# Routing tables made per eight token tiles, and the shared experts moved into the first expert stage

## The chip, the cores and the metric

The kernel runs on one core of one Trainium2 chip. The metric is device time in microseconds (us) for one execution. TensorE (PE) multiplies matrices, with its weight loads shown apart (PEld); VectorE (DVE), ScalarE (ACT) and GpSimd (POOL) work on tiles; SyncE (SP) issues most DMAs. The engines run their own instruction streams in order and meet only at semaphores.

## The reference

The input `x` has 32 batches of 128 tokens with 128 features, so 4096 tokens; `ctx` has 77 context rows per batch. The reference applies four blocks one after the other, each with a layernorm of `x` ahead, a tanh gate, and a residual:

```
x = x + tanh(g_xattn[0]) * L0_xattn(layernorm(x), ctx, ctx)   # 16 heads, l2-normalised q and k, no softmax,
                                                              # then its own layernorm and a GELU MLP
x = x + tanh(g_ffn[0])   * L0_ffn(layernorm(x))               # 64 experts, 8 per token, plus shared experts
x = x + tanh(g_xattn[1]) * L1_xattn(layernorm(x), ctx, ctx)   # sigmoid attention
x = x + tanh(g_ffn[1])   * L1_ffn(layernorm(x))               # 16 experts, 4 per token
```

The change is in the second block. Its routing and its experts:

```
scores = sigmoid(x @ gate_w.T); choice = scores + gate_bias
grp = choice.reshape(T, 8, 8)                       # 8 groups of 8 experts
group_scores = sum(top_k(grp, 2)); keep the 4 best groups, others to 0
topk_idx = top_k(masked, 8); w = 2.5 * scores[topk_idx] / sum
out = sum over the 8 experts of w * silu(x @ Wg.T) * (x @ Wu.T) @ Wd.T
      + silu(x @ Sg.T) * (x @ Su.T) @ Sd.T          # shared: 176 = 2 * 88 inner features
```

## The kernel before, in words

A tile is one batch of 128 tokens; a group is four tiles. The 32 tiles are two halves of 16 (`c` is 0 or 1). The order of stages is: attention of half 0, MLP and routing of half 0 (`ffn`, on VectorE `mlp`), attention of half 1, MLP and routing of half 1, experts of half 0, experts of half 1, and the second layer, which streams all groups. The order within every engine's stream is written out by hand.

**Attention**, per tile: VectorE normalises the tile and its context (`z`, `vn`), TensorE transposes them (`T`) and makes q and k; ScalarE squares them and takes roots; VectorE sums the squares and scales (`queries`, `keys`); TensorE transposes the queries (`qT`, line 1806), multiplies keys with values (`p`), and then with the heads' joint weights (`g`) and the queries (`o`). On VectorE, `body(b)` does z of tile b+2, the output `y` of tile b-2, the `residual` of tile b, and queries, vn and keys of tile b+1. Most bodies of a half are a loop of the engine with a register.

**Routing of a half** runs in these steps. `tile_stats` and `routed_z` give the normalised rows XR (on VectorE); `rows` and `logits` transpose them and multiply by the gate (TensorE), `scores` takes the sigmoid (ScalarE). `choose(c, h, parts)` finds the eight experts of each token for the eight tiles of part h, in nine pieces (0 to 8), and ends in counts; `ranks` and `total` turn these into each token's rank at its expert with triangular matmuls (TensorE; ScalarE copies them out). `slot_counts` or `counts_a`/`counts_b`, `positions` or `positions_of`, and `rows_of_positions` make the row in the sorted list to which each token goes (VectorE). GpSimd then scatters the rows by these positions, one indirect DMA for each of a tile's eight experts, 128 DMAs per half, and a small table of slots (`slot_table`, `table_of_both`) tells TensorE which expert a block of sorted rows belongs to.

In half 0 all 16 tiles are routed at once: VectorE makes `choose` of both parts, then counts, positions, rows and table for 16 tiles (lines 1544 to 1562, 1628 to 1652), all ahead of the queries of tile 16; GpSimd scatters beside the tile loop of half 1, paced by its matmuls (`attention_pace`). In half 1, part 0 is routed ahead of the first expert stage, part 1 within it: pieces 0 to 8 of `choose` at steps 0 to 8, ranks at step 10, counts, positions and rows at steps 12 to 17. A token of part 1 gets a place in a second list behind that of part 0, by a threshold.

**Shared experts**: groups 0 to 3 are computed in the MLP stage of half 0, around the start of attention, each with four up matmuls and 16 down (`shared_up`, `shared_down`, `shared_h`, `shared_x`); groups 4 to 7 in the first expert stage, from step 20 on, five steps for a group (`shared_step`, `shared`).

**Expert stages**: 48 steps for each half. A step transposes a block of 4 slots of 128 sorted rows, multiplies by gate and up weights (`gu`), transposes the product (`hT`) and multiplies by the down weights (`down`); VectorE makes the product `h` and the weighted output `y_out`. SyncE loads blocks and stores results. Its first load of a half waits until all scatters of that half have landed (`p_sc`, line 852), and in half 0 also until the MLP is done (line 862). After the last scatter GpSimd goes on to gathers.

Of the kernel before, what the change touches and what calls it, by code (L numbers as in the profile page):

```python
# [30 lines left out]
U32 = mybir.dt.uint32  # L31
# [6 lines left out]
B = 32  # L38
# [24 lines left out]
R_LN1G, R_LN1B, R_BO, R_B2, R_BV, R_GBIAS, R_GB1, R_END = 0, 128, 256, 384, 512, 640, 704, 720  # L63

# [31 lines left out]
def build(nc, a):  # L96
    one = lambda i: bass.ds(i, 1)
    ctx = ExitStack()
    with ctx:
# [3 lines left out]
        def sem(name):  # L103
# [25 lines left out]
        SGW = sb("SGW", [P, 4, EI])  # L129
        SDW = sb("SDW", [EI, 2, D])  # L130
# [11 lines left out]
        BSX = sb("BSX", [P, 2, TC, 6])  # L142
        STX = sb("STX", [P, 3, 2, TC])
# [12 lines left out]
        QT, GB = (QTA, RT5[:, 3072:4096]), (GBA, RT5[:, 2048:3072])  # L156
        ZC, VN = RT5[0:NC_CTX, 1024:1024 + D], RT5[0:NC_CTX, 1152:1152 + D]
        QNT, KNT = RT5[:, 1280:1280 + D], RT5[:, 1408:1408 + NC_CTX]
# [6 lines left out]
        SIL = A1[0:EI, 2560:3072]  # L165
        SHH = [ZT[0:EI, :], A1[0:EI, 6656:7168]]
        SIL2, SHH2 = ([A1[0:EI, i + 2048 * u:i + 1024 + 2048 * u].rearrange("p (c n) -> p c n", c=2) for u in range(2)]
                      for i in (3072, 4096))

# [74 lines left out]
        NRK = 3  # L244
# [26 lines left out]

        def shared_step(c, k):
            n = k - SHARED
            return (n // 5 + GC, n % 5) if c == 0 and 0 <= n < 5 * GC else None
# [18 lines left out]
        SHARED = 20  # L293
        RANKS_AT, TOTAL_AT = 10, 11
# [159 lines left out]
        def layer2_dve(dve, S, bn, stats, add_rows, add_to_x):  # L454
# [133 lines left out]
            def stream():  # L588
                dve.wait_ge(ld_l, 16 * 12)
# [51 lines left out]
        def layer2_pe(pe):  # L641
# [12 lines left out]
            def weights():  # L654
                pe.wait_ge(ld_l, 16 * 12)
# [136 lines left out]
        def _(sp):  # L792
# [18 lines left out]
            sp.dma_start(SGW[:, :, :], a["sgu"]).then_inc(ld_r, 16)  # L811
# [37 lines left out]
            for c in range(CHUNKS):  # L849
# [11 lines left out]
                if c == 0:  # L861
                    sp.wait_ge(m_x, B // G + 1)
# [55 lines left out]
        def _(pool):  # L918
# [20 lines left out]
            def scatter(c):  # L939
                pool.wait_ge(t_rw, c + 1)  # L940
                pool.wait_ge(zeroed, 16 * CHUNKS)
                lo, _ = chunk_tiles(c)
                for t in range(TC):
                    b = lo + t

                    if c and t == 2 * G:
                        pool.wait_ge(t_rw, CHUNKS + 1)
                    if t == 1 + 2 * G * c:
# [3 lines left out]
                    if t == 3 + 2 * G * c:  # L952
                        pool.wait_ge(t_ted, 16 * (c + 1))
                        pool.dma_start(TER[0:1, c * SLOTS:(c + 1) * SLOTS], te_d[c:c + 1, :]).then_inc(t_ter, 16)
                    for k in range(TOPK):
# [5 lines left out]
                        ).then_inc(p_sc[t % 2], 16)  # L961
# [1166 lines left out]
```

## Time and profile before

| quantity | value |
|---|---|
| median of 3 runs | 1161.27 us (1157.53 to 1162.96) |
| the profiled execution, its own time | 1160.4 us |
| its span, first to last instruction | 1158.4 us |
| mean granted TensorE clock | 0.962 |
| busy: PE, PEld, DVE | 1050.1 (91%), 803.0 (69%), 860.1 us (74%) |
| busy: ACT, POOL | 619.2 (53%), 509.6 us (44%) |
| chain that ended last | PE 67%, DVE 22%, issue 4%, ACT 3%, DMA 2% |

The times of the rows below are microseconds from the start of the span of that one profiled execution. A matmul on 32-bit data stands as two instructions. The granted clock is 1.00 at 2.4 GHz.

### The profile page before, as it was taken

The numbers are of one execution on the slowest core, as the hardware profiler recorded it, in microseconds if no ns is written. First come the engines' busy times: TensorE is split into PE (matmuls) and PEld (weight loads), VectorE is DVE, ScalarE is ACT, GpSimd is POOL, SyncE is SP. The second block draws the span as 40 slices with busy tenths as digits, with TensorE's granted clock in tenths as the row PEclk, the third lists the DMA queues.
The fourth block names the chain that finished last, engine by engine and source line by source line (L and its number), as shares of the span: only waits on it lengthen the run. The fifth ranks groups of instructions, "written<-read, shape, count | busy, mean of one in ns | idle before, by whom it ended". The sixth has DMA issues, their size and how long they took to land.

```text
span 1158.4 us, 21632 instructions
## 1 busy us (share of the span) xinstructions
PE 1050.1 (91%) x6903; PEld 803.0 (69%) x6903; DVE 860.1 (74%) x2866; ACT 619.2 (53%) x1080; POOL 509.6 (44%) x520
## 2 busy tenths in 40 slices
PE   4999998967799998969999969998989998999998
PEld 2556665644456666659988969997976666766776
DVE  4988887687888886678765435878785988979743
ACT  2556654434456664535544434554537666756775
POOL 0000000000577777006777777777736777771000
PEclk9999999988899999979999988999989999989999
DMA  9999300000011112415666656775654555454231
GB/s 268 317 283 304 136 1 1 1 1 1 31 49 54 53 53 64 92 55 186 221 196 207 223 195 193 222 219 180 211 172 169 194 185 168 146 209 172 120 134 71
DMA packets 106148, 166.70 MB, mean 144 GB/s; under 512 B 13663, under 2 KB 64855, under 8 KB 101401
## 3 DMA queue, kind: packets, MB, share of 16 engines
q1 hardware_dynamic: 89534, 131.79, 34.8%
q0 software_dynamic: 16512, 33.59, 9.5%
q8 instruction: 59, 0.97, 0.4%
q14 instruction: 43, 0.35, 0.1%
HBM read 95.86 MB, written 69.47 MB: 143 GB/s over the span
## 4 chain that ended last, share of the span: by engine, by line
PE 67%; DVE 22%; issue 4%; ACT 3%; DMA 2%; POOL 0%; SPq 0%; DVEq 0%; ACTq 0%
PE PS L1987 8%; PE PS L727 6%; PE PS L2006 6%; PE PS L715 6%; PE PS L1831 5%; PE PS L1821 4%; PE PS L1798 4%; PE PS L1814 4%; PE PS L1793 4%; PE PS L1979 3%; PE PS L1996 3%; PE PS L1806 2%; PE PS L1891 2%; DVE sb_A L552 2%; PE PS L1884 2%
## 5 line engine op out<-in xcount | busy, mean ns | idle before, releaser
L958 POOL DMA_INDIRECT sorted_rows<-sb_XR,sb_POS x256 | 248.6, 971 | 437.3 <-PE PS L1806 298.0
L977 POOL DMA_INDIRECT sb_Y<-sorted_out,sb_POS x256 | 258.5, 1010 | 101.7 <-issue 65.2
L727 PEld LDWEIGHTS PS<-sb_RT,sb_A 128*128 128x128 f32 x1024 | 132.5, 192 | 76.3 <-issue 45.8
L727 PE MATMUL PS<-sb_RT,sb_A 128*128 128x128 f32 x1024 | 137.8, 278 | 8.1 <-DVE sb_A L552 7.9
L1987 PE MATMUL PS<-sb_WGU,sb_A 128*128 x768 | 133.5, 317 | 0.0
L1690 DVE TENSOR_TENSOR sb_A<-PS,sb_A 128x512 f32<-128x512 f32 x96 | 66.3, 691 | 75.2 <-PE PS L2006 72.6
L552 DVE SCALAR_TENSOR_TENSOR sb_A<-sb_A,sb_RW 128x512 f32<-128x512 f32 x124 | 85.1, 689 | 46.2 <-ACT sb_A L403 44.3
L2006 PE MATMUL PS<-sb_RW,sb_A 88*128 x768 | 105.4, 281 | 13.9 <-DVE sb_A L1690 13.8
L1987 PEld LDWEIGHTS PS<-sb_WGU,sb_A 128*128 128x128 f32 x768 | 117.9, 193 | 0.0
L715 PE MATMUL PS<-sb_WGU,sb_RT 128*128 128x512 f32 x224 | 116.2, 600 | 0.0
L403 ACT ACTIVATE sb_A<-sb_A 128x512 f32<-128x512 f32 x128 | 91.6, 716 | 41.3 <-DVE sb_A L552 41.3
L2006 PEld LDWEIGHTS PS<-sb_RW,sb_A 88*128 88x128 f32 x768 | 98.9, 196 | 17.5 <-issue 17.4
L397 ACT ACTIVATE sb_A<-PS,sb_A 128x512 f32<-128x512 f32 x128 | 87.2, 682 | 41.0 <-PE PS L715 40.6
L1136 ACT ACTIVATE sb_A<-PS 128x512 f32<-128x512 f32 x96 | 57.3, 597 | 76.7 <-PE PS L1979 76.3
L1292 DVE TENSOR_REDUCE sb_N<-sb_A 128x16 f32<-128x1024 f32 x64 | 77.6, 1212 | 10.4 <-ACT sb_A L1010 10.4
L1297 DVE TENSOR_TENSOR sb_A<-PS,sb_RN 128x1024 f32<-128x1024 f32 x64 | 78.2, 1222 | 2.2
L1023 ACT ACTIVATE sb_A<-PS 128x1024 f32<-128x1024 f32 x48 | 49.1, 1023 | 52.0 <-PE PS L1814 31.1
L1821 PEld LDWEIGHTS PS<-sb_AW,sb_A 128*64 128x64 f32 x1024 | 55.2, 137 | 28.5 <-ACT sb_A L1023 24.7
L1979 PE MATMUL PS<-sb_CON,sb_A 128*128 128x128 f32 x384 | 60.0, 281 | 10.0 <-issue 8.5
L1793 PE MATMUL PS<-sb_AW,sb_RT 128*128 128x512 f32 x128 | 63.6, 622 | 2.6 <-ACT sb_RT L1004 2.6
L1821 PE MATMUL PS<-sb_AW,sb_A 128*64 128x128 f32 x1024 | 63.0, 276 | 2.2 <-ACT sb_A L1023 2.2
L1798 PE MATMUL PS<-sb_AW,sb_RT 128*77 128x512 f32 x128 | 61.7, 604 | 0.0
(327 smaller groups left out, 1913.5 us busy)
## 6 DMA issues: line engine op xcount, KB each, us to landing
sb_RW<-routing SPq DMA_DIRECT2D x31, 1024.0 KB, 5.1
sorted_rows<-sb_RT SPq DMA_DIRECT2D x2, 12288.0 KB, 77.6
sb_A<-sorted_rows SPq DMA_DIRECT2D x96, 256.0 KB
sorted_out<-sb_A SPq DMA_DIRECT2D x96, 256.0 KB
sb_WGU<-in_wgu SPq DMA_DIRECT2D x1, 5664.0 KB, 61.9
sorted_rows<-sb_XR,sb_POS POOLq DMA_INDIRECT x256
sb_Y<-sorted_out,sb_POS POOLq DMA_INDIRECT x256
sb_RW<-in_wd SPq DMA_DIRECT2D x1, 2816.0 KB
```

The source lines that it names most:

```text
L403: nc.scalar.activation(SG[j % 2], HM[j % 4], ACT.Silu, scale=-ALPHA, bias=CAP[:, E1:E1 + 1]).then_inc(l_sg, 1)
L552: v.scalar_tensor_tensor(SX[k % 4], SG[k % 2], (LIMIT + 1.0) / ALPHA, weights, ALU.mult, ALU.mult).then_inc(l_sx, 1)
L715: mm(bank(j % 4), W1E[:, j % E1, :], tt(j // E1), start=True, stop=True).then_inc(l_h, 1)
L727: ins = mm(PS[:, 4 + g % 2, t * D:(t + 1) * D], SX[k % 4][:, t * P:(t + 1) * P], W2E[:, e, :], start=False, stop=(e == E1 - 1 and t == G - 1))
L958: pool.indirect_dma_start(out=xs[c], in_=XR[:, t, :], in_offset=None, out_offset=bass.IndirectOffsetOnAxis(ap=POS[:, b * TOPK + k:b * TOPK ...
L977: pool.indirect_dma_start(out=GBUF[r][:, k * D:(k + 1) * D], out_offset=None, in_=ys[c], in_offset=bass.IndirectOffsetOnAxis(ap=POS[:, b * ...
L1793: ins = mm(PS[:, 1 + j, :], QNT, WQ[:, 512 * j:512 * (j + 1)], start=True, stop=True)
L1798: ins = mm(PS[0:NC_CTX, 3 + j, :], KNT, WK[:, 512 * j:512 * (j + 1)], start=True, stop=True)
L1821: ins = mm(PS[r:r + DH, 5 + h // 8, (h // 2 % 4) * D:(h // 2 % 4 + 1) * D], PB[:, h * DH:(h + 1) * DH], WH[:, h, :], start=True, stop=True)
L1979: ins = nc.tensor.transpose(PS[:, 0, t * P:(t + 1) * P], XB[i % 4][:, t, :], ID)
L1987: ins = mm(gu_bank[i % 2][:, t, 0:1 + 2 * EI], EXT[i % 2][:, t * P:(t + 1) * P], WGU[:, e[t], :], start=True, stop=True)
L2006: ins = mm(PS[:, 6, t * D:(t + 1) * D], EHT[i % 2][:, t * P:(t + 1) * P], WD[:, e[t], :], start=True, stop=True)
```

## The change

Half 0 is now routed like half 1, in two parts of eight tiles. Only counts, positions and rows of part 0 stand ahead of the tile loop of half 1, and behind the queries and keys of tile 16; the logits' sigmoid and pieces 5 to 8 of `choose` stand ahead of these. The rest of part 1 goes into the bodies of tiles 2 to 13 of the loop on VectorE, with ranks and total on TensorE in tiles 8 and 9; that loop is written out. The scatters of tiles 8 to 15 wait for their own positions. In half 1, part 0's pieces 5 to 8, counts, positions and rows go into the first expert stage's steps -1 to 5, the rows, logits and `choose` of part 1 to steps 6 to 20, its ranks to step 22 and its tables to steps 24 to 33. All eight groups of shared experts stand in that stage, four steps for a group, with the 176 inner features cut 128 + 48 instead of 88 + 88, so that three matmuls do for four. The first expert load waits for the last MLP matmul (`m_o`) instead of its residual (`m_x`). In attention, `residual` and `vn` each lose an instruction (a shift `SHIFT` is added in `y`; `vn` reads `ZC`). Some buffers move.

```diff
-        SHARED = 20
-        RANKS_AT, TOTAL_AT = 10, 11
+        RANKS_A, TOTAL_A, COUNTS_A = 1, 2, 3
+        ROWS_AT, LOGITS_AT, CHOOSE_AT = (8, 9), 10, 12
+        RANKS_AT, TOTAL_AT = 22, 23
+        SHARED_AT = [*range(4, 8), *range(12, 20), *range(24, 44)]
+        T_RANKS, T_TOTAL = 8, 9
...
@@ sync
                 if c == 0:
-                    sp.wait_ge(m_x, B // G + 1)
+                    sp.wait_ge(m_o, B // G)
...
-                        if q == 6:
-                            sp.wait_ge(t_rw, CHUNKS + 1)
+                        if q == 9:
+                            sp.wait_ge(t_rw, 2 * CHUNKS)
...
-                        if q >= 7:
-                            part = slice((q - 7) * 4, (q - 7) * 4 + 4)
+                        if q >= 9:
+                            part = slice((q - 9) * 8, (q - 9) * 8 + 8)
...
@@ gpsimd, scatter(c)
-                pool.wait_ge(t_rw, c + 1)
+                pool.wait_ge(t_rw, 2 * c + 1)
...
-                    if c and t == 2 * G:
-                        pool.wait_ge(t_rw, CHUNKS + 1)
-                    if t == 1 + 2 * G * c:
+                    if t == 2 * G:
+                        pool.wait_ge(t_rw, 2 * c + 2)
+                    if t == 1 + 2 * G:
...
-                        ).then_inc(p_sc[t % 2], 16)
+                        ).then_inc(p_sc[t // (2 * G)], 16)
...
@@ scalar, attention(c, begin)
                     qk_in(lo)
+                    if c:
+                        scores(1, 6)
                     q_sq(lo)
...
                 else:
+                    ranks_out(c - 1, 0)
+                    total_out(c - 1, 0, 7)
                     roots(lo, 1)
...
@@ vector, attention
                 def residual(b):
                     i = b - lo
-                    S.step(v.tensor_scalar(Y[:, b, :], X[:, b, :], meanx[:, one(i)], rstdx[:, one(i)],
-                                           ALU.subtract, ALU.mult))
-                    S.done(v.tensor_tensor(Y[:, b, :], Y[:, b, :], ROWS[:, R_BO:R_BO + D], ALU.add))
+                    S.done(v.scalar_tensor_tensor(Y[:, b, :], X[:, b, :], rstdx[:, one(i)], ROWS[:, R_BO:R_BO + D],
+                                                  ALU.mult, ALU.add))
...
-                if c:
-                    slot_counts(c - 1)
-                    positions(c - 1)
-                    eight_positions()
-                    rows_of_positions(c - 1)
-                    slot_table(c - 1)
                 queries(lo)
                 keys(lo)
+                if c:
+                    counts_a(c - 1)
+                    positions_of(0)
+                    rows_of_positions(c - 1, 0, 2 * G)
+
+                def routing(n):
+                    if n == 2:
+                        choose(c - 1, 1, (0,))
...
+                    elif n == 7:
+                        choose(c - 1, 1, (7, 8))
+                    elif n == 8:
+                        chosen_scores(c - 1, 0)
+                    elif n == 9:
+                        counts_b(c - 1, 0)
+                        counts_b(c - 1, 1)
+                    elif n == 10:
+                        positions_of(1, 0)
+                        positions_of(1, 1)
+                    elif n == 11:
+                        positions_of(1, 2)
+                        rows_of_positions(c - 1, 2 * G, TC)
...
-                S.loop(first, hi - 2, body, 10 if c + 1 < CHUNKS else 9)
+                for b in range(first, hi - 2):
+                    body(b, c > 0 and b < lo + 2)
+                    if c:
+                        routing(b - lo)
...
@@ vector, mlp(c), behind choose 0 to 4 of part 0 and x(lo + 3)
-                dve.wait_ge(m_z, hi)
-                tile_stats(slice(2 * G, TC))
-                routed_z(c, 2)
-                routed_z(c, 3)
-                choose(c, 0, range(5, 7))
-                choose(c, 0, range(7, 9))
                 if c == 0:
-                    shared_h(0)
-                    shared_h(1)
+                    dve.wait_ge(m_z, hi)
+                    tile_stats(slice(2 * G, TC))
+                    routed_z(c, 2)
+                    routed_z(c, 3)
                     attention(c + 1, True)
-                    shared_x(0)
-                    choose(c, 1, range(0, 2))
...
+                    choose(c, 0, range(5, 9))
...
@@ vector, experts(c)
-                    counts_a()
-                    positions_of(0)
-                    rows_of_positions(last, 0, 2 * G)
+                    choose(last, 0, (5,))
+
+                def routing(k):
+                    if k == -1:
+                        choose(last, 0, (6,))
+                    elif k == 0:
+                        choose(last, 0, (7, 8))
+                    elif k == 1:
+                        dve.wait_ge(m_z, B // G)
+                        tile_stats(slice(2 * G, TC), part=0)
...
+                    elif k == COUNTS_A:
+                        counts_a(last)
+                    elif k == COUNTS_A + 1:
+                        positions_of(0)
+                    elif k == COUNTS_A + 2:
+                        rows_of_positions(last, 0, 2 * G)
...
@@ tensor, attention, tile loop
                     k(b + 1)
+                    if c and b == lo + T_RANKS:
+                        pe.wait_ge(a_y, b)
+                        ranks(c - 1, 1)
+                    if c and b == lo + T_TOTAL:
+                        pe.wait_ge(a_y, b)
+                        pe.wait_ge(t_rout, 3)
+                        total(7, GC)
                     g(b)
...
@@ tensor, ffn(c), behind down(lo + 3)
-                    attention(c + 1, between)
-                    shared_down(2)
-                    shared_down(3)
...
+                    attention(c + 1, lambda: logits(1, 6))
                     ranks(c, 0)
-                    pe.wait_ge(t_s, 2 * CHUNKS)
-                    total(6, GC // 2)
+                    pe.wait_ge(t_rout, 1)
+                    total(7, GC // 2)
...
@@ tensor, experts(c), shared(g, j)
-                    if j < 4:
-                        mm(bank(7, 1, 0, EI), SGW[:, j, :], XT4[g], start=True, stop=True)
+                    if j < 2:
+                        mm(bank(7), shared_w[j], XT4[g], start=True, stop=True).then_inc(r_gu, 1)
+                    elif j == 2:
+                        mm(bank(7, 1, 0, S_END - S_GU), shared_w[2], XT4[g], start=True, stop=True).then_inc(r_gu, 1)
                     else:
                         for t in range(G):
...
```

## Rows read from the trace of the kernel before

**Rows 1.** Stretches of stages: length, each engine's busy time, TensorE clock, DMA share, GB/s.

```profile
26.90:74.60 47.70, 42.75 (x264) 25.52 (x265) 42.46 (x135) 24.78 (x40) 0.00 (x0) 0.94 1.04 305
238.40:295.57 57.17, 35.53 (x153) 21.88 (x151) 43.85 (x191) 19.02 (x32) 0.00 (x0) 0.79 0.00 1
295.57:461.40 165.83, 160.43 (x1108) 104.73 (x1108) 134.93 (x298) 95.12 (x153) 123.81 (x128) 0.99 0.15 50
461.40:501.10 39.70, 34.08 (x200) 24.68 (x200) 26.56 (x126) 19.31 (x26) 1.91 (x2) 1.00 0.35 78
501.10:522.90 21.80, 12.54 (x63) 11.34 (x62) 17.78 (x87) 7.30 (x11) 0.00 (x0) 0.61 0.24 73
522.90:687.40 164.50, 162.03 (x1233) 151.29 (x1231) 103.43 (x364) 76.79 (x150) 124.19 (x129) 1.00 0.64 207
```

**Rows 2.** Timeline of PE, 290 to 320 us: start, duration, engine, line, operation, count.

```profile
295.57 1.97 PE L1806 MATMUL PS<-sb_CON,sb_A 128*128 128x128 f32 x8 [11.89 <-DVE sb_A L1297]
...
306.47 1.07 PE L1806 MATMUL PS<-sb_CON,sb_A 128*128 128x128 f32 x8 [0.79 <-ACT sb_A L1027]
...
316.59 1.04 PE L1806 MATMUL PS<-sb_CON,sb_A 128*128 128x128 f32 x8
```

**Rows 3.** Timeline of ACT, second half's attention about to start.

```profile
284.32 1.28 ACT L1019 ACT_TABLE_LOAD   x1
```

**Rows 4.** Timeline of DVE, routing pieces for eight tiles, 494 to 530 us.

```profile
494.62 0.69 DVE L1480 TENSOR_TENSOR sb_RT<-sb_RT,sb_ROWS 128x512 f32<-128x512 f32 x1 [2.07 <-ACT sb_RT L1091]
...
500.33 0.20 DVE L1505 TENSOR_SCALAR sb_RT<-sb_RT 128x64 f32<-128x64 f32 x1
...
509.77 0.68 DVE L1507 TENSOR_TENSOR sb_RT<-sb_RT 128x512 f32<-128x512 f32 x1
...
514.80 0.23 DVE L1524 TENSOR_TENSOR sb_CSB<-sb_CSB,sb_RT 128x64 bf16<-128x64 bf16 x1
...
517.39 0.20 DVE L1569 TENSOR_SCALAR sb_RT<-sb_NT 128x64 uint32<-128x64 f32 x1 [2.37 <-ACT sb_NT L1069]
...
522.62 0.23 DVE L1651 TENSOR_TENSOR sb_POS<-sb_POS,sb_RT 128x64 uint32<-128x64 uint32 x1
```

**Rows 5.** Timeline of PE, between second MLP and first expert stage.

```profile
510.82 3.55 PE L1907 MATMUL PS<-sb_GWT,sb_Y 128*128 128x64 f32 x16
...
516.40 1.09 PE L1979 MATMUL PS<-sb_CON,sb_A 128*128 128x128 f32 x4
```

**Rows 6.** Timeline of DVE, two tiles of the second half's attention; idle before in brackets.

```profile
402.08 0.35 DVE L1277 TENSOR_SCALAR sb_Y<-sb_X,sb_STX  x1
...
413.27 1.22 DVE L1292 TENSOR_REDUCE sb_N<-sb_A 128x16 f32<-128x1024 f32 x1 [0.40 <-ACT sb_A L1010]
```

**Rows 7.** Timeline of POOL, first and last of the second half's 128 scatters.

```profile
523.12 0.95 POOL L958 DMA_INDIRECT sorted_rows<-sb_XR,sb_POS  x1 [59.38 <-DVE sb_POS L1651]
...
687.74 0.96 POOL L958 DMA_INDIRECT sorted_rows<-sb_XR,sb_POS  x1 [0.30 <-issue]
```

**Rows 8.** Timeline of SP's queue, loads of the first expert stage at steps 19, 39, 41.

```profile
581.47 0.43 SPq L855 DMA_DIRECT2D sb_A<-sorted_rows  x1
...
661.74 0.43 SPq L855 DMA_DIRECT2D sb_A<-sorted_rows  x1
...
667.68 0.46 SPq L855 DMA_DIRECT2D sb_A<-sorted_rows  x1
```

**Rows 9.** Timelines of SP, PE and DVE, start of the second expert stage.

```profile
690.47 0.33 SPq L864 DMA_DIRECT2D sb_AW<-in_ctxT  x1
...
695.82 1.09 PE L1979 MATMUL PS<-sb_CON,sb_A 128*128 128x128 f32 x4 [8.46 <-issue]
...
701.73 0.52 DVE L1677 TENSOR_TENSOR sb_A<-sb_A,PS 128x352 f32<-128x352 f32 x1 [13.64 <-ACT sb_A L1142]
```

**Rows 10.** Busy times as in rows 1, two stretches of the first expert stage.

```profile
540.00:570.00 30.00, 30.00 (x249) 29.93 (x248) 22.79 (x92) 15.76 (x32) 22.95 (x24) 1.00 0.69 224
...
600.00:630.00 30.00, 30.00 (x213) 25.92 (x212) 15.16 (x44) 12.86 (x26) 22.99 (x25) 1.00 0.65 197
```

More of the change, by code:

```diff
@@ L142, in build @@
         BSX = sb("BSX", [P, 2, TC, 6])
+        SHIFT = sb("SHIFT", [P, TC])
         STX = sb("STX", [P, 3, 2, TC])
@@ L1255, in attention_stats @@
                 norms(BSX[:, :, tiles, :], STX[:, 0, :, tiles], STX[:, 1:3, :, tiles], STW[:, :, :, tiles], True)
+                S.step(v.scalar_tensor_tensor(SHIFT[:, tiles], STX[:, 0, 0, tiles], -1.0, STX[:, 1, 0, tiles], ALU.mult,
+                                              ALU.mult))
             def attention(c, begin=False):
@@ L1310, in y @@
                         dve.wait_ge(a_qt, b + 3)
-                    v.tensor_tensor(Y[:, b, :], bank(7)[:, 0:D], Y[:, b, :], ALU.add).then_inc(a_y, 1)
+                    S.wait()
+                    v.scalar_tensor_tensor(Y[:, b, :], bank(7)[:, 0:D], SHIFT[:, one(b - lo)], Y[:, b, :], ALU.add,
+                                           ALU.add).then_inc(a_y, 1)
                     dve.wait_ge(a_y, b + 2)
@@ L1410, in mlp @@
                 if c:
-                    for i in range(2):
-                        dve.wait_ge(p_sc[i], 16 * TOPK * (TC // 2) * c)
+                    dve.wait_ge(p_sc[0], 16 * TOPK * (TC // 2) * c)
                 else:
@@ L1870, in attention, with rows, logits @@
                 o(hi - 1).then_inc(a_o, 1)
+            def rows(g, b):
+                pe.wait_ge(r_z, g + 1)
+                for t in range(G):
+                    ins = nc.tensor.transpose(PS[:, b, t * P:(t + 1) * P], XR[:, g % GC * G + t, :], ID)
+                ins.then_inc(r_t, 1)
+            def logits(n, b):
+                pe.wait_ge(r_te, 2 * n + 2)
+                for i in (2 * n, 2 * n + 1):
+                    for t in range(G):
+                        ins = mm(PS[:, b, (i % 2 * G + t) * E:(i % 2 * G + t + 1) * E],
+                                 XT4[i][:, t * P:(t + 1) * P], GWT[:], start=True, stop=True)
+                ins.then_inc(r_l, 1)
             def ffn(c):
@@ L2046, in experts @@
                         early(k)
+                    elif k == RANKS_A:
+                        ranks(CHUNKS - 1, 0)
+                    elif k == TOTAL_A:
+                        pe.wait_ge(t_rout, NRK + 1)
+                        total(7, GC // 2)
+                    elif k in ROWS_AT:
+                        if k == ROWS_AT[0]:
+                            pe.wait_ge(r_x, 1)
+                        else:
+                            pe.wait_ge(r_te, B // G - 1)
+                        rows(B // G - 2 + ROWS_AT.index(k), 7)
+                    elif k == LOGITS_AT:
+                        logits(2 * CHUNKS - 1, 7)
                     elif k == RANKS_AT:
+                        pe.wait_ge(r_x, 3)
                         ranks(CHUNKS - 1, 1)
```

336 lines of the change are left out of this document (139 added, 197 removed).

## Prediction

> **What bounds the kernel now.** I read the busy times of every engine by stage first [rows 1], then the timelines at each seam between stages. TensorE is busy in 162.0 of the 164.5 us of the first expert stage and in 160.4 of the 165.8 us of the second half's attention. Two stretches are different: from 238.4 to 295.57 us it works 35.5 of 57.2 us, and from 501.1 to 522.9 us 12.5 of 21.8, both at a lowered clock (0.79 and 0.61 granted). There VectorE makes the routing tables. A third gap, 687.4 to 695.8 us, is not VectorE's: GpSimd scatters rows from 523.12 to 687.74 us without a pause [rows 7], SyncE may load the second expert stage only when all have landed, and TensorE's first transpose of that stage is at 695.82 us [rows 9]. So three chains count: VectorE's tables, TensorE's work, and GpSimd's scatters, which the tables start.
>
> I follow one moment to the end: that transpose, T0 of the second expert stage, at 695.82 us. What follows it (second expert stage, second layer) issues the same work with the same offsets from it, since the gather also starts when the last scatter is out; I carry it over unchanged.
>
> **First attention stage.** Per tile the change takes one subtraction out of `residual` and one out of `vn`. The one in `residual` takes 0.35 us [rows 6], the other I price alike: 0.65 us with the steps between them, less about 0.1 for the wait that `y` gets. In the first five tiles VectorE is busy 42.5 of 47.7 us while TensorE idles 5 [rows 1], so it shows there: 2.5 us after two added SHIFT steps (bounds 0 and 3.5). Later tiles follow TensorE.
>
> **Seam after the first MLP stage.** Before, the first eight transposes of queries in the tile loop (line 1806) are at 295.57 us, the second at 306.47, the third at 316.59 [rows 2]. After: nothing changes until VectorE has the second half's routed rows, and without `shared_h` it goes on to z and values of tile 16 (1.9 us, to 249.0) and the parts 5 to 8 of `choose` (509.77 to 515.03, 5.3 us [rows 4]), to 254.3. TensorE meanwhile does tile 16's transposes, the logits, q, k and the ranks. It has been idle since 238.4, and after the like pause at the other seam the 16 logits took 3.55 us at the low clock [rows 5]; with q and k at about the same I put k's end at 259.5. ScalarE then squares, copies the next tile's inputs and loads a table (1.28 us [rows 3]): its roots come at 263, and VectorE has normalised tile 16's queries at 265 and its keys at 268.3. Now counts, positions and rows of eight tiles (517.39 to 522.85, 5.5 us [rows 4]), to 273.8. Then tile 17's z, residual and queries, 4.4 us: 278.2, where before stands 306.47. Its keys come 1.5 us late for TensorE, so at the third transpose 26.5 us are won. Bounds: 31 with TensorE at full clock throughout, 22 with the low clock until the loop. The removed shared work (21 us of TensorE) is inside this, not beside it.
>
> **Second attention stage.** A tile takes TensorE 10.1 us [rows 2]; VectorE waits 0.40 us of it for a square [rows 6], so its chain is 9.7 and becomes 9.05. Into tiles 2 to 13 come the second choice, the counts, positions, table and scores: `choose` 0 to 4 (494.62 to 500.53) and 5 to 8 [rows 4], cut over six tiles, then 2.5, 2.9, 3.2, 1.6 for the tables (those of rows 4 plus the threshold steps of the first expert stage) and 1.25 and 1.85 for scores, estimates by the number of elements: 1.5 to 3.2 us a tile. Chain and addition make 10.3 to 12.2. I walked it tile by tile, letting a query be 2.6 us late before TensorE waits for keys: it falls behind from tile 4 on and loses 9 us until the last tile, 0.8 of them for the ranks on TensorE. Before, the scores alone had cost 2.0 us between 316.59 and 338. So the stage ends 26.5 + 2.0 - 9 - 1 (last tile) = 18.4 us earlier, 20.9 with the first attention stage. Bounds of the loss: 1 (VectorE never late) and 17 (every addition in full, 25 us, less 12 tiles by 0.65).
>
> **Second MLP stage.** 39.7 us [rows 1] as before: its last projection ends at 501.1 - 20.9 = 480.2.
>
> **Where the stall goes.** The second part of the first half's positions is out in tile 11, at 401.6. The 64 scatters of that part go unpaced. Between the first and last of 128 are 164.6 us with two table DMAs [rows 7], 1.28 us each; 64 of them with both tables make 82. The last starts at 483.2 and SyncE's loads go behind its landing. At the other seam it was 8.1 us from the last scatter's start to the transpose [rows 7, 9], of which some 0.7 are two context loads (0.33 for one to issue [rows 9]) that aren't here: T0 of the first expert stage at 489.5 (487 to 491), where without this wait 484 would do. Before it was 516.40 [rows 5]. This is what is late next.
>
> **First expert stage.** From T0 to VectorE's first product were 5.9 us at the other seam [rows 9]: 495.5. That product stands ahead of `choose` parts 6 to 8, the statistics, the counts, positions and rows, all queued between the steps (each step has 1.55 us of VectorE's own: 0.52 for the product [rows 9], three small ones, the output's 0.7): the first eight tiles' rows come out in step 5, some 23 us later, 518.5; before 522.85 [rows 4]. GpSimd scatters 64 rows to 600. Then TensorE's steps: a bare one takes 2.97 us (661.74 to 667.68, two), and the 20 with shared experts took 80.3, so a group adds 5.2 [rows 8]. With three instead of four matmuls up, and one being at most 1.0 us, I take 4.4 for a new group (4.2 to 5.2). From step 5 to step 29 lie 24 steps: 71 bare, 16 for a little over three and a half groups, 6 for rows, logits, ranks, total and two table loads: 93. The second part's rows are out at 611.5 (605 to 622). GpSimd has waited 11 us and needs 82 more: last scatter at 693.2, T0 of the second stage 8.1 us later, 701.2. TensorE ends its stage near 685 and waits.
>
> **Sum.** 701.2 - 695.8 = +5.4 us. The profiled execution took 1160.4 us around its span of 1158.4; it is 0.9 below the median of 1161.27. 1160.4 + 5.4 = 1166. The 57 us seam is won by half and paid back in three places: a busier VectorE, scatters of the first half that now end after the MLP, and scatters of the second half that pause for a table twelve steps later. The moved loads of the second layer (512 KB pieces late in the stage) are hidden by DMA engines that are busy 0.64 of that stage [rows 1]; uncovered they would cost 2 us. The 56 KB by which the shared weights grow come where the DMA engines are full (1.04), but nothing waits for them before the first expert stage; uncovered 0.2 us.
>
> **Rivals.**
> *Slower: VectorE becomes the bound of the first expert stage.* A step with a shared product (0.62, like the expert's by its columns) and a long part of `choose` (1.87) asks 4.04 us of VectorE, against TensorE's 3.8; bank 7 also hands each group round TensorE, ScalarE, VectorE and back. For it: these sums are close. Against it: before, steps with `choose` ran at 3.4, no more than their sum. If the 24 steps take 4.25 us each instead of 3.9, +8: 1174. It decides from the point where step 29 falls after 612, and each us goes to the end.
> *Faster: the scatters don't pause.* If step 29 falls before the first 64 are out (600), GpSimd runs 164.6 us from 518.7: last at 683.3, T0 691.4, -4.4, and with a second attention stage that loses 3 instead of 9, 1150. Against it: 24 steps would need 3.4 us each.
> *Slower: VectorE's routing slows GpSimd's scatters.* The change puts 25 us of routing beside the scatters of each half. With VectorE busy 22.8 of 30 us GpSimd issued 24 scatters in 22.95 us, with VectorE at 15.2 it issued 25 in 22.99 [rows 10]: the pace did not depend on VectorE, so I count nothing for it and give it little. If the scatters of the second half grew by the 25 us, 1191. The Trainium skill, "SBUF — State Buffer", section "SBUF: two separate sides", has this rule: a DMA issued by GpSimd gets no descriptors while VectorE holds the port pair that the two share. By it the time would be the 1191, by the rows the 1166.
> *The first half's scatters don't hold the first expert stage and VectorE is rarely late:* 1159.
>
> **Chances.** As summed 0.45 (its own range 1160 to 1172), VectorE as the bound 0.22, scatters without a pause 0.18, slowed scatters 0.03, the last 0.12. About 0.5% (5.8 us) around 1161.3 is what a measurement can tell from no change. Faster by more: most of the faster rival, 0.17. Slower by more (above 1167.1): both slower rivals and some third of my own case, 0.41. Same: 0.42. Range 1153 to 1177: the bounds of the seam (±4.5), of VectorE's lateness (±8), of the 24 steps (-6, +10), taken together as independent.
>
> **What would show it.** Right: the loop's second transposes 26 to 31 us earlier; attention tiles of 10.8 to 12 us from tile 4 on, with TensorE waiting for keys; SyncE's first expert load released by scatters, not by the MLP; a pause of about 11 us in GpSimd's scatters near 600; 8 us or more of idle TensorE before the second expert stage. Wrong: no pause there, or a gain at the end of the second MLP stage under 15 or over 26 us.

## Result and profile after

Over 17 runs of each, the changed kernel takes 1167.95 us (median) and the kernel before 1161.64; the ratio is 1.0057, with a 95% interval of 1.0041 to 1.0073. The change makes the kernel some 0.6% slower. The forecast was 1166.0. The interval lies on both sides of the 0.5% that parted "same" from "slower" there, so the runs do not say which of the two it is.

The profiled execution took 1164.16 us around a span of 1162.4, 3.8 below the median of its kernel; the one before was 1.2 below its own. Of the 6.3 us between the medians the two traces so show about 4. All moments below are from one traced execution of each kernel.

The stages of the changed kernel: first the seam after the first MLP stage, then the second half's attention, the second MLP stage, the pause behind it, the first expert stage and the pause behind that (columns as in [rows 1]).

```profile
234.00:258.40 24.40, 13.20 (x46) 8.50 (x46) 16.38 (x74) 8.63 (x14) 0.00 (x0) 0.65 0.00 0
258.40:428.00 169.60, 161.80 (x1119) 104.94 (x1119) 145.23 (x395) 97.66 (x155) 93.11 (x95) 0.99 0.11 36
428.00:468.30 40.30, 34.14 (x201) 24.68 (x200) 27.45 (x126) 19.32 (x26) 30.85 (x32) 1.00 0.47 123
468.30:478.54 10.24, 0.00 (x0) 0.03 (x1) 4.71 (x17) 0.00 (x0) 4.88 (x5) 0.62 0.30 88
478.54:688.60 210.06, 202.36 (x1373) 178.04 (x1373) 124.23 (x444) 95.74 (x178) 121.28 (x126) 0.97 0.52 167
688.60:700.91 12.31, 0.04 (x2) 0.04 (x1) 0.69 (x1) 0.00 (x0) 9.29 (x10) 0.52 0.52 166
```

The seam has shrunk from 57 to 24 us. In place of the one pause that stood between second MLP and first expert stage there are still 10 us, and ahead of the second expert stage 12 in place of 8. TensorE's timeline has the same moments (the transposes of queries of tiles 16, 17, 18 and 31, then the first transpose of each expert stage):

```profile
258.43 1.42 PE L1807 MATMUL PS<-sb_CON,sb_A 128*128 128x128 f32 x8 [1.07 <-DVE sb_A L1306]
...
272.33 1.06 PE L1807 MATMUL PS<-sb_CON,sb_A 128*128 128x128 f32 x8 [0.79 <-ACT sb_A L1035]
...
282.53 1.04 PE L1807 MATMUL PS<-sb_CON,sb_A 128*128 128x128 f32 x8
...
417.32 1.04 PE L1807 MATMUL PS<-sb_CON,sb_A 128*128 128x128 f32 x8
...
478.54 1.09 PE L1950 MATMUL PS<-sb_CON,sb_A 128*128 128x128 f32 x4 [10.28 <-DMA sb_A<-sorted_rows]
...
700.91 1.09 PE L1950 MATMUL PS<-sb_CON,sb_A 128*128 128x128 f32 x4 [12.27 <-issue]
```

Against [rows 2] tiles 17 and 18 are 34.1 us earlier (306.47 to 272.33, 316.59 to 282.53); against [rows 5] the first expert stage begins 37.9 us earlier (516.40 to 478.54). Against [rows 9] the second begins 5.1 us later (695.82 to 700.91); this last moment, TensorE's first transpose of the second expert stage, is called T0 from here on. So 43 us are lost inside the first expert stage. GpSimd's timeline shows how; these are the first scatters of each part and the last of all:

```profile
267.13 1.11 POOL L966 DMA_INDIRECT sorted_rows<-sb_XR,sb_POS  x1 [266.68 <-DVE sb_POS L1630]
...
391.08 0.95 POOL L966 DMA_INDIRECT sorted_rows<-sb_XR,sb_POS  x1 [39.87 <-DVE sb_POS L1630]
...
508.25 1.28 POOL L966 DMA_INDIRECT sorted_rows<-sb_XR,sb_POS  x1 [33.85 <-DVE sb_POS L1630]
...
609.30 1.28 POOL L966 DMA_INDIRECT sorted_rows<-sb_XR,sb_POS  x1 [19.39 <-DVE sb_POS L1630]
...
693.35 0.95 POOL L966 DMA_INDIRECT sorted_rows<-sb_XR,sb_POS  x1 [0.31 <-issue]
```

In [rows 7] the second half's 128 scatters began at 523.12 and ran through. Now they begin 14.9 us earlier, at 508.25, and not 37.9: the first eight tiles' table, which before was made in the pause ahead of the stage, is made between its steps. That loses 23.0 us. Then GpSimd stands still for 19.4 us, until VectorE has the other eight tiles' rows in step 29. 14.9 earlier less 19.4 waited, and the rest of 0.6 in the scatters, is the 5.1 us. What follows T0 is as long as before: 461.0 to 465.1 us to the end of the span in all eleven traces (462.6 before, 461.5 changed).

### The profile page after: what moved, and what is told of

It is laid out like the page before. It is cut to its first block, busy times and chain, and to the rows that moved or that the text cites. A ratio compares the mean times of both kernels' runs of the same rounds, so it can differ in the third digit from the quotient of the medians.

```text
span 1162.4 us, 21133 instructions
## 1 busy us (share of the span) xinstructions
PE 1053.8 (91%) x6888; PEld 804.8 (69%) x6888; DVE 843.1 (73%) x2832; ACT 621.8 (53%) x1080; POOL 513.5 (44%) x520
## 4 chain that ended last, share of the span: by engine, by line
PE 58%; DVE 22%; issue 7%; POOL 6%; DMA 3%; ACT 3%; SPq 0%; POOLq 0%; DVEq 0%; ACTq 0%
PE PS L1958 8%; PE PS L1977 6%; PE PS L735 6%; PE PS L723 5%; POOL sorted_rows L966 5%; PE PS L1822 3%; PE PS L1799 3%; PE PS L1832 3%; PE PS L1950 3%; PE PS L1794 3%; PE PS L1815 3%; PE PS L1967 3%; PE PS L2004 2%; DVE sb_A L560 2%; DVE sb_N L1301 1%
## 5 line engine op out<-in xcount | busy, mean ns | idle before, releaser
L966 POOL DMA_INDIRECT sorted_rows<-sb_XR,sb_POS x256 | 252.4, 986 | 439.0 <-DVE sb_POS L1630 359.8
L1958 PE MATMUL PS<-sb_WGU,sb_A 128*128 x768 | 136.0, 321 | 0.0
L1669 DVE TENSOR_TENSOR sb_A<-PS,sb_A 128x512 f32<-128x512 f32 x96 | 66.3, 691 | 89.7 <-PE PS L1977 87.9
L1977 PE MATMUL PS<-sb_RW,sb_A 88*128 x768 | 107.0, 284 | 12.5 <-DVE sb_A L1669 12.3
L411 ACT ACTIVATE sb_A<-sb_A 128x512 f32<-128x512 f32 x128 | 91.6, 717 | 45.2 <-DVE sb_A L560 45.2
L1950 PE MATMUL PS<-sb_CON,sb_A 128*128 128x128 f32 x384 | 60.7, 283 | 24.1 <-issue 12.3
L1950 PEld LDWEIGHTS PS<-sb_CON,sb_A 128*128 128x128 f32 x384 | 47.1, 147 | 25.3 <-issue 25.2
L1145 ACT ACTIVATE sb_A<-PS 88x512 f32<-88x512 f32 x96 | 56.1, 584 | 5.9 <-PE PS L1967 5.9
```

The source lines that it names most:

```text
L411: nc.scalar.activation(SG[j % 2], HM[j % 4], ACT.Silu, scale=-ALPHA, bias=CAP[:, E1:E1 + 1]).then_inc(l_sg, 1)
L966: pool.indirect_dma_start(out=xs[c], in_=XR[:, t, :], in_offset=None, out_offset=bass.IndirectOffsetOnAxis(ap=POS[:, b * TOPK + k:b * TOPK ...
L1950: ins = nc.tensor.transpose(PS[:, 0, t * P:(t + 1) * P], XB[i % 4][:, t, :], ID)
L1958: ins = mm(gu_bank[i % 2][:, t, 0:1 + 2 * EI], EXT[i % 2][:, t * P:(t + 1) * P], WGU[:, e[t], :], start=True, stop=True)
L1977: ins = mm(PS[:, 6, t * D:(t + 1) * D], EHT[i % 2][:, t * P:(t + 1) * P], WD[:, e[t], :], start=True, stop=True)
```

## Experiments

Each kernel was timed against the kernel before. The names of the runs stand in the table further down; "first start" and "second start" are the moments at which GpSimd starts the second half's two parts. VectorE's rows of step 5 release the first, its rows of step 29 the second (step 27 in e6, 26 in e7).

**e1: the short matmuls down with 128 rows.** The shared experts' hidden size is cut 128 + 48, and a group's matmuls down alternate between the two.

```
- for n, m in enumerate((P, S_LO)):
+ for n, m in enumerate((P, P)):      # rows 48 to 127 meet zero weights
...
```

> The short matmuls down of a shared group read 128 rows instead of 48 (80 of them against zero weights); nothing else changes. Theory (my price of a shared group was too low: 16 matmuls down that alternate between 128 and 48 rows take 3.25 us, where the old ones of 88 rows took 1.8): they take about 1.75 us, step 29, which lies behind four of them, comes 6 us earlier (609.3 to 603), GpSimd's pause shrinks from 19.4 to about 13.4 us, and the second expert stage's first transpose comes at 695 instead of 700.9; the ratio to the kernel before is about 1.000 instead of 1.0057. Rival 1 (VectorE bounds these steps): TensorE gets its 1.5 us a group back as idle time, step 29 stays near 609 and the time as it is, 1.0057. Rival 2 (the two row counts are not what makes them slow): the 16 still take 3.2 us and nothing moves.

TensorE's timeline of one group down, first the changed kernel, then e1:

```profile
509.25 0.39 PE L2004 MATMUL PS<-sb_SDW,sb_ZT 128*128 128x128 f32 x2
509.57 0.48 PE L2004 MATMUL PS<-sb_SDW,sb_A 48*128 48x128 f32 x2
...
512.07 0.48 PE L2004 MATMUL PS<-sb_SDW,sb_A 48*128 48x128 f32 x2
512.49 0.64 PE L1967 MATMUL PS<-sb_CON,sb_A 128*88 128x128 f32 x4
```

```profile
512.87 0.39 PE L2004 MATMUL PS<-sb_SDW,sb_ZT 128*128 128x128 f32 x2
513.09 0.39 PE L2004 MATMUL PS<-sb_SDW,sb_A 128*128 128x128 f32 x2
...
514.43 0.39 PE L2004 MATMUL PS<-sb_SDW,sb_A 128*128 128x128 f32 x2
514.65 0.60 PE L1967 MATMUL PS<-sb_CON,sb_A 128*88 128x128 f32 x4
```

From the first down to the next transpose: 3.24 us against 1.78. GpSimd and TensorE of e1:

```profile
607.20 1.28 POOL L966 DMA_INDIRECT sorted_rows<-sb_XR,sb_POS  x1 [14.01 <-DVE sb_POS L1630]
```

```profile
696.90 1.09 PE L1950 MATMUL PS<-sb_CON,sb_A 128*128 128x128 f32 x4 [19.51 <-issue]
```

In this execution everything from tile 17 on lay 3.7 us later, so intervals are compared: from the first start (511.86) to the second it is 95.3 us instead of 101.05. The ratio is 0.9991 (0.9975 to 1.0007), 1.000 was expected. Four groups lie in between, 5.8 us of computed saving and 5.7 measured: VectorE does not bound these steps.

**e9: the same rows, other order.** The changed kernel with the loops over tiles and over the two row counts exchanged, so that eight matmuls of 128 rows are followed by eight of 48. The flags that begin and end the sum in PSUM move with the order: one begin and one end for the group, where each tile had its own.

> The changed kernel with the matmuls down of a shared group in another order: the four of 128 rows first, then the four of 48 (eight and eight as the profile counts them), where they alternated. Theory (changing the number of rows from one weight load to the next is what costs): one change a group instead of eight, the 16 take about 1.9 us instead of 3.25, step 29 and T0 come 5 us earlier as in the run with 128 rows throughout, ratio about 1.000. Rival (a matmul of 48 rows is slow by itself): the eight of 48 rows take 0.2 us each in a row, the 16 take 2.5 us, step 29 comes 3 us earlier, ratio 1.003. Second rival (neither): 3.2 us, 1.0057.

```profile
508.47 1.06 PE L2004 MATMUL PS<-sb_SDW,sb_ZT 128*128 128x128 f32 x8
509.45 1.16 PE L2004 MATMUL PS<-sb_SDW,sb_A 48*128 48x128 f32 x8
510.54 0.64 PE L1967 MATMUL PS<-sb_CON,sb_A 128*88 128x128 f32 x4
```

TensorE's timeline: 2.07 us for the sixteen, 0.98 for the eight of 128 rows and 1.09 for the eight of 48 and the change that follows them. The 48 rows are not slow by themselves; the change is. The second start comes 96.5 us after the first instead of 101.05, T0 is at 695.0; the ratio is 1.002 (0.9993 to 1.0046). By time alone this does not separate the theory (1.000) from the first rival (1.003); the timeline does.

**e2: one group of shared experts behind the table.**

```
- SHARED_AT = [*range(4, 8), *range(12, 20), *range(24, 44)]
+ SHARED_AT = [*range(4, 8), *range(12, 16), *range(24, 48)]
...
```

> The third group of shared experts goes from steps 16 to 19 to behind the second part's total; groups 3 to 7 follow it, so that the last ends in step 47. The work is the same. Theory (the second stage starts when GpSimd has scattered the part whose rows come out in step 29): step 29 comes 5.9 us earlier, at 603.4; the pause is 13.5 us; T0 of the second stage is at 695.0; the ratio is 1.0006. Rival (T0 follows the sum of TensorE's work in the stage, which stays): T0 stays at 700.9 and the ratio at 1.0057.

```profile
602.54 1.27 POOL L966 DMA_INDIRECT sorted_rows<-sb_XR,sb_POS  x1 [13.34 <-DVE sb_POS L1630]
```

```profile
694.05 1.09 PE L1950 MATMUL PS<-sb_CON,sb_A 128*128 128x128 f32 x4 [6.25 <-issue]
```

GpSimd's pause is 13.3 us and T0 694.05; the ratio is 1.0005 (0.9992 to 1.0018), 1.0006 was expected. TensorE does the same work and only ends it nearer to T0: it waits 6.25 us there instead of 12.27. The two starts lie 94.6 us apart, so the one group weighed 6.4 us. The date of the table sets T0, not the amount of work.

**e4: both.** The run's name speaks of three edits; it holds these two, as its expectation says.

> 128-row matmuls down, and the third group behind the total, without the earlier routing in attention. Theory: step 29 comes 10.6 us earlier (three groups ahead of it at 4.4 us instead of four at 5.9), at 598.7, the pause is 8.8 us, T0 690.3, TensorE's stage ends near 676, the ratio is 0.9966: faster than the kernel before. Rival (VectorE bounds the steps from 12 to 29): under half of it is won, T0 696 or later, the ratio 1.001 or more.

```profile
599.93 1.28 POOL L966 DMA_INDIRECT sorted_rows<-sb_XR,sb_POS  x1 [9.36 <-DVE sb_POS L1630]
```

T0 is at 690.16 and the ratio 0.9965 (0.9949 to 0.998), as expected: faster than the kernel before. Between the starts lie 90.4 us; against e1 the one group weighed 4.9 us.

**e3: the routing in attention one tile earlier.** `routing(n)` does at tile n what it did at n + 1, `T_RANKS, T_TOTAL = 7, 8` instead of 8, 9.

> Every piece of routing in the second half's attention loop goes one tile earlier, its ranks and totals on TensorE too. Theory (the first expert stage waits for the first half's scatters, 7 us beyond the end of the second MLP stage): GpSimd starts the second 64 scatters 10 us earlier (391 to 381) and lands the last near 465.5, before the MLP's last matmul (468.3); SyncE's first load is then released by that matmul and TensorE's first expert transpose comes at 471.5 instead of 478.5; all that follows shifts by 7, T0 of the second stage to 694, the ratio to 0.9997. Rival (VectorE has no room at these tiles): attention's last tiles come later by about what is won, the MLP ends at 472 or later, and T0 moves by 3 us or less.

SyncE's first expert load, and TensorE's first transpose of that stage:

```profile
469.12 11.55 SPq L863 DMA_DIRECT2D sb_A<-sorted_rows  x8
```

```profile
471.85 1.09 PE L1950 MATMUL PS<-sb_CON,sb_A 128*128 128x128 f32 x4 [2.84 <-DMA sb_A<-sorted_rows]
```

In the changed kernel the load was issued at 475.74, 7.4 us after the MLP's last matmul ended (468.3). Here it follows that matmul (465.20 + 3.81) at once, and attention pays nothing: from tile 17 to tile 31 it takes 144.99 us in both. So the first half's scatters did hold the first expert stage, for 6.7 us. Of these T0 got 4.7 (696.17) and the ratio 1.0025 (1.001 to 1.004), short of the expected 0.9997. Of the missing 2 us, 1.7 are in the stretch between the two starts, which in this execution lasted 102.7 us. The like windows, e3 and then the changed kernel:

```profile
553.30:604.27 50.97, 49.68 (x336) 43.81 (x336) 32.55 (x117) 22.29 (x44) 22.92 (x25) 0.97 0.48 156
```

```profile
560.00:609.30 49.30, 48.00 (x336) 42.17 (x336) 32.91 (x117) 22.30 (x44) 22.89 (x25) 1.00 0.50 159
```

The same 336 matmuls took 1.7 us longer at a granted clock of 0.97. The clock fell at one place, from 1.00 to 0.50 between 557 and 559 us, where TensorE was busy without a break. It is right behind the third group's alternating matmuls down:

```profile
556.64 0.95 PE L1967 MATMUL PS<-sb_CON,sb_A 128*88 128x128 f32 x4
557.39 1.06 PE L1950 MATMUL PS<-sb_CON,sb_A 128*128 128x128 f32 x4
558.24 2.35 PE L1958 MATMUL PS<-sb_WGU,sb_A 128*128 x8
```

Five microseconds later the same three take 0.60, 0.60 and 1.37 us. Such a fall, inside the first expert stage and with no wait of half a microsecond in the 10 us ahead of it, is in four traces: the changed kernel (at 631 us), e2 (624), e3 and e8 (577). These are the four that alternate between the row counts, and it comes within one group's matmuls down or right behind them. The other seven have none. In the changed kernel and in e2 it falls behind the second start and so does not move T0; e8 has it ahead, and 102.7 us between its starts too. With one fall among eight groups and one trace of each kernel this is a link, and the cause stays open.

**e5, e6, e7: towards a version that beats both.** e5 is e4 with e3's edit. e6 puts the nine parts of the second choice into seven steps, and e7 begins them a step earlier:

```
- elif 0 <= k - CHOOSE_AT < 9: choose(last, 1, (k - CHOOSE_AT,))
+ elif k in CHOOSE:            choose(last, 1, CHOOSE[k])
...
+ CHOOSE = dict(zip(range(11, 18), ((0,), (1, 2), (3,), (4,), (5,), (6,), (7, 8))))
+ RANKS_AT, TOTAL_AT = 19, 20     # e6: range(12, 19) and 20, 21
...
```

The shared groups that stand behind the total move up with it.

> e4's two edits (128-row matmuls down, third shared group behind the total) with e3's earlier routing in attention. Theory: the two gains lie one behind the other on one chain (first half's scatters, then the second half's) and add: first expert transpose at 472, step 5 at 501.6, step 29 at 593 (90.4 later as in e4, and 1.7 as e3 showed on top), pause 9.5 us, T0 of the second stage 684, ratio 0.992. Rival (they cover the same time): not below 0.996.

> e5 with the nine parts of the second choice in seven steps (two pairs share a step), so that ranks, totals, counts and rows come two steps earlier. Theory (TensorE's steps set the date of the table, VectorE has room): rows two bare steps earlier, at 587; the first 64 scatters are out at 583; pause 4 us; T0 678, ratio 0.987. Rival (VectorE bounds the steps with choose): those seven steps take the time that the nine took, the rows stay near 593, ratio 0.992.

> e6 with the second choice beginning in the step behind the logits (11 instead of 12), all that follows one step earlier. Theory: rows at 584, pause 1 us or none, T0 675.5, and from here GpSimd's 164 us from step 5 set T0 with TensorE's end of stage (669) close behind; ratio 0.985. Rival (VectorE waits for the scores in that step and hands the delay to TensorE): as e6, 0.987 or more.

GpSimd's restart in e5, e6 and e7, one kernel a fence:

```profile
592.99 1.28 POOL L966 DMA_INDIRECT sorted_rows<-sb_XR,sb_POS  x1 [8.51 <-DVE sb_POS L1630]
```

```profile
589.66 1.28 POOL L967 DMA_INDIRECT sorted_rows<-sb_XR,sb_POS  x1 [2.74 <-DVE sb_POS L1631]
```

```profile
589.30 1.28 POOL L967 DMA_INDIRECT sorted_rows<-sb_XR,sb_POS  x1 [1.05 <-DVE sb_POS L1631]
```

The two gains add, and a little more: in e5 T0 is 18.1 us earlier than in the changed kernel, where e3 alone had 4.7 and e4 alone 10.8, and the 1.7 us that e3 lost to the clock are not lost here (0.9893, 0.9878 to 0.9908). All three ratios are lower than was expected. Each step that the table comes earlier takes 2.6 us off the interval between the starts (90.1, 85.0 and 82.4 us), little less than the 2.97 of a bare step, so VectorE has room for two parts in one step. In e7 next to no pause is left: 0.9831 (0.981 to 0.9851). e6 has 0.9836 (0.9814 to 0.9858), so the two are not told apart; e7's median is the lowest of the study, 1.7% under the kernel before.

**e8: `residual` and `vn` as before.** The changed kernel with one subtraction more in each per attention tile, and the shift in `y` taken out again.

> The changed kernel with residual and vn as they were before (one subtraction more in each per attention tile). Theory (VectorE is the late engine in the first five tiles and in the tiles with routing): the fifth tile loop's transpose is at 74.6 instead of 71.2; the second half's attention, that lost 3.7 us to routing, loses 7 to 10; the rows of the first half's second part come out 7 to 10 later than 391, T0 moves by as much; ratio 1.012 to 1.014. Rival (TensorE covers it in the second half): only the 3.5 us of the first tiles come back, ratio 1.009.

The ratio is 1.0179 (1.0161 to 1.0196), more than expected. From tile 17 to tile 31 attention takes 150.66 us instead of 144.99, so the routing fits beside it only with the shorter chain. Not all of the 5.7 us is VectorE's: in the longest tile (13.71 us) TensorE waited 1.70 us for VectorE and then ran at the low clock, where four matmuls took 3.58 us instead of 1.88. The second part of the first half's rows comes out at 401.95 (391.08). A further 4.3 us are lost where the second MLP stage begins. The windows from tile 31's transpose to the MLP's last matmul, e8 and then the changed kernel:

```profile
429.89:485.20 55.31, 46.16 (x278) 33.57 (x276) 33.69 (x156) 22.76 (x31) 42.20 (x45) 0.94 0.38 103
```

```profile
417.32:468.30 50.98, 42.85 (x278) 31.53 (x276) 33.22 (x152) 22.56 (x30) 39.09 (x41) 1.00 0.41 108
```

The same 278 matmuls, at 0.94 of the clock: they took 3.3 us longer, and a wait for VectorE 1.1. The first tiles do not bear the theory out: from the first transpose of queries to the fifth e8 takes 45.6 us, and kernels that have the short form lie between 44.2 and 45.8.

All runs by the same moments (us; "rest" is T0 less first start less pause):

| kernel | first expert transpose | first start | pause | T0 | rest | ratio |
|---|---|---|---|---|---|---|
| before | 516.40 | 523.12 | 0 | 695.82 | 172.7 | 1 |
| changed | 478.54 | 508.25 | 19.39 | 700.91 | 173.3 | 1.0057 |
| e1_down128 | 482.16 | 511.86 | 14.01 | 696.90 | 171.0 | 0.9991 |
| e2_group_late | 478.21 | 507.93 | 13.34 | 694.05 | 172.8 | 1.0005 |
| e3_route_early | 471.85 | 501.56 | 21.04 | 696.17 | 173.6 | 1.0025 |
| e4_all_three | 479.81 | 509.51 | 9.36 | 690.16 | 171.3 | 0.9965 |
| e5_early_and_late | 473.31 | 502.88 | 8.51 | 682.86 | 171.5 | 0.9893 |
| e6_choice_short | 475.00 | 504.71 | 2.74 | 679.66 | 172.2 | 0.9836 |
| e7_choice_first | 477.36 | 506.94 | 1.05 | 678.96 | 171.0 | 0.9831 |
| e8_long_residual | 490.22 | 521.47 | 21.04 | 715.97 | 173.5 | 1.0179 |
| e9_rows_grouped | 477.75 | 507.46 | 15.41 | 695.00 | 172.1 | 1.0020 |

In eleven kernels T0 is the moment at which the second half's first rows are out, plus GpSimd's pause, plus 171 to 173.6 us of scatters and of the way from the last scatter to TensorE (7.6 us in the changed kernel). Whatever is won elsewhere counts only so far as it moves the first two.

## Why the prediction was right, and where it was not

**The chain was the right one.** First half's scatters hold the first expert stage; the table of step 29 comes after GpSimd has run dry; TensorE waits for the second stage (12.3 us, "8 or more" was the sign). The first was moved alone by e3, the second by e1, e2 and e9, and T0 followed. The third shows in e2, where TensorE had the same work and T0 came 6.9 us earlier.

**Its sum came out by luck, by two errors that cancel.** T0 was forecast at 701.2 and is at 700.91. Stretch by stretch:

| stretch | forecast | measured | error |
|---|---|---|---|
| up to the first expert transpose | 489.5 | 478.54 | -11.0 |
| to the first start | 29.0 | 29.7 | +0.7 |
| to the second start | 93 | 101.05 | +8.1 |
| to T0 | 89.7 | 91.6 | +1.9 |

The prediction's own signs say so too. The second MLP stage ended 32.8 us earlier (501.1 to 468.3), and a gain over 26 us there was named as a sign of being wrong. The transposes of tiles 17 and 18 came 34.1 us earlier, not 26 to 31. GpSimd's pause was there, but 19.4 us long and not about 11. There is a slip in the working besides: its terms for the first expert transpose, 483.2 + 8.1 - 0.7, make 490.6 and not 489.5.

*The first, -11.0, is made of two terms.* The third transpose came 34.1 us earlier instead of 29.0: at the seam I let q and k follow the logits too late, k's end at 259.5 (257.0 with the first attention's 2.5 us), where TensorE had it at 253.4. And of the loop it says "it falls behind from tile 4 on and loses 9 us": from tile 17 to 31 there are 145.0 us, that is 3.7 over fourteen tiles of 10.09. Tiles of 10.8 to 12 us were forecast; three took over 10.8. e8 shows that the shorter chain was needed, but with it VectorE is late rarely. My walk added the full length of each piece to a chain of 9.7 us, which I had from one wait of 0.40 us [rows 6]. VectorE waits three times in such a tile of the kernel before, and is busy 8.43 of 10.09 us:

```profile
403.18 1.22 DVE L1292 TENSOR_REDUCE sb_N<-sb_A 128x16 f32<-128x1024 f32 x1 [0.42 <-ACT sb_A L1010]
...
405.00 0.17 DVE L1295 TENSOR_SCALAR sb_RN<-sb_RN 128x16 f32<-128x16 f32 x1 [0.60 <-ACT sb_RN L1019]
...
409.04 0.39 DVE L1295 TENSOR_SCALAR sb_RN<-sb_RN 77x16 f32<-77x16 f32 x1 [0.29 <-ACT sb_RN L1019]
```

In the changed kernel VectorE is busy 126.8 of the 145.0 us, so there was still room. That the overlooked waits took the pieces in is argued from these sums; no run tried it. The last rival (0.12, 1159) had VectorE rarely late and the first half's scatters not holding the first expert stage: its first half came about, its second did not. Its 1159 has no working; by the sum's own terms (first expert transpose at 476) it would have been near 1152.

*The second, +8.1, is one mis-sized term.* "I take 4.4 for a new group" and "a little over three and a half groups": it was four groups, and a group is 5.9 us by the same reckoning, because its matmuls down take 3.24 us (1.46 more than with 128 rows throughout). Moved alone, a group weighed still more, 6.4 us in e2. With 4.4 and three groups the same formula gives 71 + 13.2 + 6 = 90.2, and e4, which has just that, measured 90.4; with four, 94.6, and e1 measured 95.3, so there too a group weighs 4.9 and not 4.4. The bounds of 4.2 to 5.2 did not hold it: both ends came from groups of one row count.

**The first attention stage** gained 3.5 us instead of 2.5 between the two traces, but e8 says that the cause I gave is not shown: without the shorter `residual` and `vn` the same stretch is no longer than in some kernels that have them.

**The rivals.** *VectorE as the bound of the first expert stage* gave nearly the right interval (its 24 steps at 4.25 us, measured 4.21) for the wrong reason. TensorE is busy 99.57 of these 101.05 us and VectorE 65.17:

```profile
508.25:609.30 101.05, 99.57 (x701) 87.98 (x701) 65.17 (x240) 49.25 (x93) 62.45 (x65) 1.00 0.53 167
```

e1, e6 and e7 settle it: TensorE's time taken out came back as time. *Scatters without a pause* was wrong for this kernel, but is nearly what e7 is (1.05 us). *VectorE slows the scatters*: the rest column is 172.7 us in the kernel before and 171.0 to 173.6 in the others. This column alone does not decide it, since the kernel before too routes eight tiles beside these scatters. But within the changed kernel GpSimd has 9 instructions, busy 7.56 us, from 550 to 560 us with VectorE busy 7.97 us, and 9, busy 7.55, from 650 to 660 with VectorE busy 3.75. The Trainium skill, "SBUF — State Buffer", section "SBUF: two separate sides", would have DMAs issued by GpSimd starve for descriptors while VectorE holds the shared port pair; no row here shows a scatter that did.

**What stays open.** The 17 runs lie between 1161.7 and 1176.4 us, wider than before's (1157.5 to 1165.9). The traces show one part of it, 1.7 us: the tile loop's second transpose comes 13.9 us after the first in the changed kernel, e2, e3 and e9, and 15.5 to 15.6 in the other six changed ones, as in these windows of the changed kernel and of e4:

```profile
258.40:272.30 13.90, 10.24 (x54) 5.53 (x54) 12.61 (x36) 5.83 (x9) 4.05 (x4) 0.88 0.04 15
```

```profile
258.40:273.90 15.50, 13.15 (x54) 6.52 (x55) 13.05 (x36) 5.83 (x9) 5.30 (x6) 0.69 0.06 19
```

The same 54 matmuls, at a granted clock of 0.88 and of 0.69. The start of the first attention tile differs by up to 4.4 us too (25.6 to 30.0). Whether the rest of the spread is of the same kind was not tried.

## What to carry to other kernels

A stall that is removed is paid out only at the next place where another engine's chain lets it: find that chain's fixed length (here 172 us of scatters) and ask of every edit whether it moves the moment at which it starts or puts a pause into it. Work without a deadline, like the shared experts, belongs behind the step on which such a chain waits, not ahead of it. And a sum that comes out right is no proof of its terms: compare it stretch by stretch.

## What the runs showed of the hardware

A change in the number of rows from one fp32 matmul to the next costs TensorE time. Sixteen matmuls (128 x 128) took 1.78 us with 128 rows throughout, 3.24 us alternating between 128 and 48 in pairs, 2.07 us with the row count changed once. The alternating form has eight changes more, its exit counted, the grouped form two: 0.18 and 0.15 us a change, an estimate from these three. The weight loads (PEld) of the changed kernel, then of e1, show where the time goes:

```profile
509.14 0.30 PEld L2004 LDWEIGHTS PS<-sb_SDW,sb_ZT 128*128 128x128 f32 x2
509.57 0.29 PEld L2004 LDWEIGHTS PS<-sb_SDW,sb_A 48*128 48x128 f32 x2
```

```profile
512.76 0.30 PEld L2004 LDWEIGHTS PS<-sb_SDW,sb_ZT 128*128 128x128 f32 x2
512.98 0.30 PEld L2004 LDWEIGHTS PS<-sb_SDW,sb_A 128*128 128x128 f32 x2
```

A pair of loads takes the same 0.29 to 0.30 us, but behind a change of rows it begins 0.43 us after the pair before it, and 0.22 us without a change. The Trainium skill, "TensorE: Matmul & The Clock Gate", section "LDWEIGHTS (loading the stationary operand)", says that a load of 32 rows takes the time of one of 128. The grouped order agrees with it (0.98 us for eight of 128, 1.09 for eight of 48); the alternating order adds a cost that this sentence does not have. Its section "Step-by-step: what each phase is for" says that weight loads are pulled ahead of running matmuls if the row groups do not conflict or if the load goes to a background buffer. The late loads agree with a pull-ahead that is missing at a change of rows. A conflict of row groups alone does not account for it, because in e1 128 rows follow 128 rows (the load at 512.98, while the matmuls of 512.87 still run), and the load still comes early. Why the change matters no row here shows.

The granted clock fell to the lower of its two levels (0.50, 1.2 GHz) in two kinds of place. In e8 it fell behind waits: the mean is 0.56 from 433 to 436 us, behind TensorE's wait of 1.97 us for VectorE, and 0.60 from 448 to 451, behind waits of 1.74 and 0.87 us. The changed kernel waited 0.85 us at the first place and 1.79 and 0.87 us at the second, and stayed at 1.00, so the second pair of waits does not bring it by itself. That the longer first wait is the cause was not tried. And it fell without a wait of half a microsecond, in or behind matmuls that alternate between 128 and 48 rows, in the four traces named under e3 and in none of the seven others.
